# Softmax normalisation of each half-sequence split: six heads on GpSimd, two on VectorE

**Profiler page.** The page is one execution under the profiler, slowest core; times in us unless marked ns, Lnnn a source line. Parts: engine busy times, 40 slices in busy tenths (PEclk is TensorE's granted clock), DMA queues, the critical chain, the costliest instruction groups (busy, mean ns, idle before and its releaser), DMA issues.

```text
span 3242.3 us, 65395 instructions
## 1 busy us (share of the span) xinstructions
PE 2717.2 (84%) x16476; PEld 1991.7 (61%) x16476; DVE 2171.3 (67%) x4384; ACT 2354.3 (73%) x7930; POOL 2247.2 (69%) x4582
## 2 busy tenths in 40 slices
PE   2568888898888898888889888889888888988887
PEld 2346666666666666666666666666666666666666
DVE  3477667766766666766676766776776767677652
ACT  0478777777877777877777777777887777788762
POOL 0487777777777767777776777776777777677742
PEclk9778999999999899989899989999999999999999
DMA  2233233333323333323333223233332333323211
GB/s 83 52 72 59 63 71 64 69 69 62 72 62 69 65 67 68 66 62 69 66 69 66 62 62 71 63 69 69 62 72 62 69 66 70 68 62 67 64 36 30
DMA packets 617875, 209.88 MB, mean 65 GB/s; under 512 B 548305, under 2 KB 617297, under 8 KB 617297
## 3 DMA queue, kind: packets, MB, share of 16 engines
q1 hardware_dynamic: 617552, 207.06, 30.1%
HBM read 55.99 MB, written 16.78 MB: 22 GB/s over the span
## 4 chain that ended last, share of the span: by engine, by line
PE 49%; POOL 20%; ACT 13%; issue 10%; DVE 5%; DMA 1%; POOLq 1%; SPq 0%; DVEq 0%; ACTq 0%
PE L L433 28%; PE L L454 15%; POOL pn L933 14%; ACT ex L578 8%; POOL rstd L947 3%; PE S L514 3%; ACT L578 2%; PE O L530 2%; PE L L425 1%; POOL xb L952 1%; DVE hq_lo L789 1%; ACT gelu L606 1%; DVE y L825 1%; DVE hf_lo L789 1%; POOL neg_mean L944 1%
## 5 line engine op out<-in xcount | busy, mean ns | idle before, releaser
L933 POOL TENSOR_SCALAR pn<-ex,inv_total,inv_delta 128x128 uint8<-128x128 f32 x4096 | 1859.1, 475 | 802.0 <-DVE inv_total L764 801.9
L578 ACT ACTIVATE ex<-S,shift 128x128 f32<-128x128 f32 x4096 | 1286.4, 391 | 392.8 <-POOL pn L933 382.8
L732 DVE TENSOR_REDUCE negmax<-S 128x8 f32<-128x1024 f32 x512 | 622.6, 1216 | 101.9 <-PE S L514 96.7
L578 ACT ACTIVATION_READ_ACCUMULATOR ex<-S,shift 128x1 f32 x2176 | 498.3, 229 | 0.0
L454 PE MATMUL L<-w,y 128*128 128x256 f32 x2048 | 466.1, 381 | 30.9 <-DVE hq_lo L789 30.0
L454 PE MATMUL L<-wo,o 128*128 128x256 f32 x1024 | 317.3, 437 | 156.2 <-ACT o L585 129.4
L433 PE MATMUL L<-hf_hi,w_hi 128*128 128x512 f32 x1024 | 442.2, 432 | 2.2 <-DVE hf_lo L789 1.6
L454 PEld LDWEIGHTS L<-w,y 128*128 128x128 f32 x2048 | 381.5, 190 | 88.6 <-DVE hq_lo L789 37.1
L433 PE MATMUL L<-hf_lo,w_hi 128*128 128x512 f32 x1024 | 407.0, 397 | 0.0
L433 PE MATMUL L<-hf_hi,w_lo 128*128 128x512 f32 x1024 | 406.1, 397 | 0.0
L756 DVE TENSOR_REDUCE total<-ex 128x4 f32<-128x512 f32 (+1 forms) x352 | 306.5, 871 | 40.3 <-ACT ex L578 40.2
(11 more groups left out here) (100 smaller groups left out, 4354.9 us busy)
## 6 DMA issues: line engine op xcount, KB each, us to landing
xin<-in_x SPq DMA_DIRECT2D x32, 512.0 KB, 3.9
xr<-in_x SPq DMA_DIRECT2D x32, 512.0 KB, 3.6
xin<-in_ctx SPq DMA_DIRECT2D x32, 512.0 KB, 3.5
out<-xb SPq DMA_DIRECT2D x64, 256.0 KB, 2.2
pt<-pn SPq DMA_TRANSPOSE x512, 3.1
ex<-in_ff_w SPq DMA_DIRECT2D x2, 1024.0 KB
w<-in_ff_w SPq DMA_DIRECT2D x1, 1024.0 KB, 7.6
ex<-in_a_wq SPq DMA_DIRECT2D x2, 256.0 KB
```

The costliest lines, as they stand in the source:

```text
L578: last = act.activation(ex[:, r, h * P:(h + 1) * P], S[:, 2 * r + q, (h % 4) * P:(h % 4 + 1) * P], ACT.Exp, bias=shift[:, r, h:h + 1], sca ...
L732: dve.tensor_reduce(negmax[:, r, :], heads(S[:, 2 * r:2 * r + 2, :].rearrange("p a n -> p (a n)")), AX.X, ALU.max, negate=True).then_inc(m ...
L933: last = pool.tensor_scalar(low[:, h, :, 0], ex[:, r, h * P:(h + 1) * P], inv_total[:, r, h:h + 1], inv_delta[:, 4 * att + 3:4 * att + 4], ...
```

**Timings so far.**

| what | value |
|---|---|
| median of 3 runs | 3247.81 us (3238.88 to 3249.07) |
| profiled execution, its own time | 3244.13 us |
| profiled execution, its span | 3242.3 us |
| busy: PE, DVE, ACT, POOL | 84%, 67%, 73%, 69% |
| chain that ended last: PE, POOL, ACT, DVE | 49%, 20%, 13%, 5% |
| ScalarE exponentials waiting for GpSimd's normalisation (L578 for L933) | 382.8 us in 228 waits |
| GpSimd's normalisation waiting for VectorE's reciprocals (L933 for L764) | 801.9 us in 288 waits |

**Reference program.**

```python
def _attn(x, ctx, wq, wk, wv, wo, bo, dq, dk, dv, dw):
    q, k, v = heads(x @ wq), heads(ctx @ wk), heads(ctx @ wv)
    sim = einsum('bhid,bhjd->bhij', _fq(q, dq, 128., 8), _fq(k, dk, 128., 8)) * SCALE
    attn = softmax(sim, axis=-1)
    # _fq(attn, dw, 0., 8) rounds attn/dw to an 8-bit integer
    out = einsum('bhij,bhjd->bhid', _fq(attn, dw, 0., 8), _fq(v, dv, 128., 8))
    return merge(out) @ wo + bo

h1 = ln(x);  x = attn(h1, h1, ...) + x
h2 = ln(x);  x = attn(h2, context, ...) + x
h3 = ln(x);  a, g = split(h3 @ ff_w1 + ff_b1);  x = (a * gelu(g)) @ ff_w2 + ff_b2 + x
```

**Change tried.** GpSimd normalises heads 0 to 5 of each half-sequence, VectorE heads 6 and 7. VectorE does its two behind the row maxima of the half-sequence two later than the one that it normalises, and ahead of that one's shift. A second semaphore, norm_rest, counts VectorE's part; the transposing DMA and the exponentials wait for both.

```diff
+POOL_HEADS = 6
@@ semaphores
-        ... norm_done = sem("norm_done")
+        ... norm_done = sem("norm_done"); norm_rest = sem("norm_rest")
@@ SyncE, turn
                 sp.wait_ge(norm_done, n + 1)
+                sp.sem_inc(sp_waited, 1)
+                sp.wait_ge(norm_rest, n + 1)
                 sp.sem_inc(sp_waited, 1)
@@ ScalarE, exps
                     wait(act, norm_done, n - 1)
+                    wait(act, norm_rest, n - 1)
@@ VectorE
+            def normalise_rest(it, t):
+                n, r, att = it.duo(t), t % 2, t // 8
+                dve.wait_ge(inv_done, n + 1)
+                wait(dve, pt_in[r], unit(it, t) * 16)
+                dve.sem_inc(dve_waited, 1)
+                low = pn[:, r, :].bitcast(U8).rearrange("p (h k b) -> p h k b", k=P, b=2)
+                for h in range(POOL_HEADS, 8):
+                    last = dve.tensor_scalar(low[:, h, :, 0], ex[:, r, h * P:(h + 1) * P], inv_total[:, r, h:h + 1],
+                                             inv_delta[:, 4 * att + 3:4 * att + 4], ALU.mult, ALU.mult)
+                last.then_inc(norm_rest, 1)
@@ VectorE, body
                     if f.has_duo(ft):
                         row_max(f, ft)
+                    if b1.has_duo(t1):
+                        normalise_rest(b1, t1)
@@ GpSimd, normalise
-                for h in range(8):
+                for h in range(POOL_HEADS):
```

More of the change, by code:

```diff
@@ L221, in build @@
         max_done = sem("max_done"); shift_done = sem("shift_done"); exp_done = sem("exp_done")
-        total_done = sem("total_done"); inv_done = sem("inv_done"); norm_done = sem("norm_done")
+        total_done = sem("total_done"); inv_done = sem("inv_done"); norm_done = sem("norm_done"); norm_rest = sem("norm_rest")
         pt_in = [sem(f"pt_in{r}") for r in range(2)]; o_done = sem("o_done")
```

**Outcome.** Change in run time: +0.61%.

| | median | ratio to before |
|---|---|---|
| before | 3251.95 us (12 runs) | 1 |
| changed | 3271.85 us (12 runs, 3262.63 to 3280.49) | 1.0061 (95% interval 1.0042 to 1.0081) |

The change makes the kernel 0.6% slower; 3147 us was forecast. The profiled execution took 3270.04 us, its span is 3267.9 us.

A forecast was written before the change was run, and what follows sets the result against it. Prediction: TensorE bounds some 70 us of each roughly 97 us iteration, GpSimd the other 26 (steps 0 to 4). 3248 - 117 (GpSimd's relief) + 16 (VectorE's delay) = 3147 us, range 3085 to 3215.

The forecast's parts named there:

- a shorter gap might also keep TensorE's clock up; I count nothing for it: In GpSimd's stretch, where TensorE's granted clock falls to 0.64: a possible gain, counted as nothing, only widening the range downwards.
- GpSimd bounds the stretch, and two heads less are worth 3.6 us per iteration: Steps 0 to 4, some 26 us of each iteration: four normalisations on the path, each 0.91 us shorter.
- The term of 117 us: GpSimd's saving in steps 0 to 4: 3.6 us per iteration times 32 iterations, taken off 3248 us.
- can hold: In GpSimd's stretch VectorE, busy 10.68 and 9.57 of 14 us, has room for 0.5 us more per half-sequence.
- charge of 0.5 us per iteration: In the some 70 us where TensorE is the limit, the shift and some exponentials come later: 16 us added.
- The way to a slower kernel: VectorE's 0.5 us delays the shift in eleven or twelve other steps: 184 us, 3315 us; chance of slower 0.09.

**Why the prediction was wrong.**

The prediction said 3147 us for a kernel that took 3271.85, against 3251.95 before.

**The main cause.** The change shortened TensorE's waits a little and slowed its matmuls more: idle time fell by 19.5 us, and the same 16476 matmuls were busy 45.1 us longer, with about 600 us at the lower of the clock's two levels (1.2 instead of 2.4 GHz) where the kernel before had about 500. The relief of GpSimd alone, with VectorE's two heads left out, still gave 3215.46 us, 1.0% less than before; VectorE's part, at the place that it got in the queue, cost more than that. With 14 extra matmuls per iteration in TensorE's waits, which leave the clock up through GpSimd's stretch, the changed kernel took 3170.11 us and the kernel before with the same matmuls 3268.95. Of the 2.83 us per iteration between those two, 1.29 are a fall of the clock behind the stretch that only the kernel before has; the rest, 1.54 us or some 49 us in all, is an estimate of what the change is worth at equal clock. So the mechanism of the forecast was there, and the clock and VectorE's queue decided whether it showed.

**Step that failed: "a shorter gap might also keep TensorE's clock up; I count nothing for it".** It went the other way, in two places. VectorE's two heads stood ahead of the split of the transposed context, which TensorE waits for; that wait grew from 1.0 to 1.8 us in the iteration shown, and in 10 of 25 iterations the 16 matmuls behind it took 5.4 us instead of 3.7. Moving the pair behind that split, in this one step of sixteen, brought the kernel to 3225.52 us, 0.5% faster than before. And the earlier start of TensorE after GpSimd's stretch was paid for at the lower clock: with VectorE's pair left out, TensorE reached the q2 job (the query projection of the second attention, right behind the stretch) 2.6 us earlier in each iteration, spent 7.2 us at the lower clock from there to the next transposes of the context where the kernel before spent 2.4, and the iteration was only 0.36 us shorter (95.58 by 95.94).

**GpSimd bounds the stretch, and two heads less are worth 3.6 us per iteration: right in kind, too large.** GpSimd's own saving in the stretch was 3.0 us, as six heads took more than six eighths of eight. Without VectorE's part 2.6 us arrived at the q2 job, with it and with the clock kept up 2.4. The term of 117 us is 77 to 83 us (2.4 and 2.6 times 32).

**That VectorE "can hold" the two heads in GpSimd's stretch: failed.** The mean busy share hid the queue's order. An operation was taken at 0.27 us and measured 0.463 in the mean. In step 4 of an iteration the pair took 2.44 us, beside a bias addition of 2.34 us on GpSimd and ending 0.34 us after it, and the split of a transposed activation that TensorE waits for stood behind the pair: about 0.9 us per iteration at the first output projection (wo1). At the context's split it was 0.73 us. The prediction put its charge of 0.5 us per iteration into TensorE's stretch, where 0.13 us were lost.

**The way to a slower kernel that it named, the shift delayed in every other step, for 3315 us: did not happen.** In the 42 us from the third feed-forward gate job to the transposes of the context, which hold most of those steps, the iteration lost those 0.13 us, not the 5.75 us (11.5 times 0.5) of that way.

**What to carry to other kernels.**

Before counting an engine's relief as time, look at what TensorE's clock does on either side of the gap that gets shorter: compare its busy time for the same count of matmuls, and try matmuls that nobody needs in the gap to see what the relief is worth at the full clock. Work moved to an engine with room goes behind the operations that another engine waits for; a mean busy share doesn't show that. Check as well what the donor engine runs at that moment.

**What the runs showed of the hardware.**

Two tensor_scalar operations of VectorE between SBUF tiles ended only once a long operation of GpSimd had. VectorE's two heads took 0.6 to 0.8 us in steps 0 to 3 (means) and 2.44 us in step 4, beside GpSimd's bias addition, and in the kernel before the tiny shift showed it already (timelines of VectorE and GpSimd):

```profile
1701.79 1.31 DVE L739 TENSOR_SCALAR shift<-negmax,score_scale 128x8 f32<-128x8 f32 x1
...
1700.72 2.35 POOL L952 TENSOR_TENSOR xb<-x,bias_row 128x1024 f32<-128x1024 f32 x1
```

An operation that takes 0.22 us at its shortest took 1.31 and ended at 1703.10, 0.03 us after GpSimd's (1703.07). The Trainium skill, page "SBUF — State Buffer", section "Who interferes with whom", says that a tensor_scalar of VectorE in a two-port mode and an operation of GpSimd exclude each other on a port pair that they share, and that the later one blocks for the whole of the other. These rows agree as far as the waiting goes; the mode of the two operations is not seen in them.

Extra work can make a kernel faster: 14 matmuls per iteration that nobody needs took the changed kernel from 3271.85 to 3170.11 us, and they made the kernel before slower, 1.0050 (1.0032 to 1.0067). It depends on which job the lower clock falls: in the kernel before with these matmuls it fell onto the q2 job, and the gate job behind it came at 38.89 us of the iteration instead of 38.19.
